# Graph attention: sums kept in PSUM over a block, masks for four steps, some queries gathered

### Which function is being tuned?

```python
q = (x @ Wq + bq).reshape(n, H, C)
k = (x @ Wk + bk).reshape(n, H, C)
v = (x @ Wv + bv).reshape(n, H, C)
e = (edge_attr @ We).reshape(-1, H, C)
kj = k[src] + e
vj = v[src] + e
logits = jnp.einsum('ehc,ehc->eh', q[dst], kj) / np.sqrt(C)
m = jax.lax.stop_gradient(jax.ops.segment_max(logits, dst, num_segments=n))
ex = jnp.exp(logits - m[dst])
denom = jax.ops.segment_sum(ex, dst, num_segments=n)
a = ex / (denom[dst] + 1e-16)
agg = jax.ops.segment_sum(vj * a[:, :, None], dst, num_segments=n)
return agg.reshape(n, H * C) + x @ Ws + bs
```

### Which lines change?

A step's product is now added in PSUM to the sums of its block (`start=False`); a bank is swapped when the block changes. ScalarE copies the running sum to `acc` after every step, in place of the addition of VectorE. A matmul of one column with zeros on the unused bank goes before each sum. The masks are made by VectorE, four steps in one instruction. ScalarE makes the 0/1 matrices for the queries, of three or two steps of each four; for three steps of eight the query rows are gathered by GpSimd from a table in HBM, which the node passes store. The addition of keys and values is split in two. Gather buffers go from 6 to 5.

```diff
-    NV, NG, NE, R = LAG + 4, 6, 6, 4
+    NV, NG, NE, R = LAG + 4, 5, 5, 4
+    BY_GATHER = (3, 6, 7)
+    PICKED = (0, 1, 2, 4, 5)
...
@ GpSimd
-                    if i % QUAD == 2:
-                        pick_rows(i // QUAD)
...
+                    if i % 8 in BY_GATHER:
+                        v = BY_GATHER.index(i % 8)
+                        if i >= 8:
+                            e.wait_ge(dots_done, i - 7)
+                        e.indirect_dma_start(out=q_got_rows[:, v, :], out_offset=None,
+                                             **rows_of(q_rows, k["target"][:, i:i + 1])).then_inc(q_got[v], 16)
...
@ TensorE
                 def query(i):
                     rows = k["q"][:, bass.ds(chosen.at(i), D)]
+                    if i % 8 not in PICKED:
+                        return
...
+                def clear(at):
+                    e.matmul(sums[:, bass.ds(at + 508, 1)], nought[0:1, :], nought[0:1, 0:1], start=True, stop=True)
+
                 def sum_up(n):
...
+                        e.wait_ge(taken, n)
+                        clear(512 - bank)
+                    bank = banks.at(n)
+                    e.wait_ge(masked, n // QUAD + 1)
                     e.wait_ge(weighed, n + 1)
-                    e.matmul(sums[n % 2][:, 0:VALS], mask[:, n % R, :], vals[:, n % R, :],
-                             start=True, stop=True).then_inc(summed, 1)
+                    if n % BATCH == 0 and n:
+                        e.wait_ge(rescaled, n // BATCH)
+                    e.matmul(sums[:, bass.ds(bank, VALS)], mask[:, n % (2 * QUAD), :], vals[:, n % R, :],
+                             start=False, stop=True, skip_group_check=True).then_inc(summed, 1)
...
@ VectorE
-                    e.tensor_tensor(kvj[:, ka:va + 1:va - ka, :, 0:C],
-                                    kv[:, i % NG, :].rearrange("p (t d) -> p t d", t=2).rearrange(by_head_kv, h=H),
-                                    pe_e[i % 2][:, 0:D].unsqueeze(1).to_broadcast([P, 2, D]).rearrange(by_head_kv, h=H),
-                                    ALU.add).then_inc(kvj_done, 1)
+                    e.tensor_tensor(kvj[:, i % 2, :, 0:C], kv[:, i % NG, 0:D].rearrange("p (h c) -> p h c", h=H),
+                                    pe_e[i % 2][:, 0:D].rearrange("p (h c) -> p h c", h=H), ALU.add).then_inc(kj_done, 1)
...
+                    e.tensor_tensor(kvj[:, 2 + i % NV, :, 0:C], kv[:, i % NG, D:].rearrange("p (h c) -> p h c", h=H),
+                                    pe_e[i % 2][:, 0:D].rearrange("p (h c) -> p h c", h=H), ALU.add).then_inc(vj_done, 1)
...
-                    e.tensor_tensor(rows, rows, sums[n % 2][:, 0:VALS], ALU.add).then_inc(added, 1)
+                def make_masks(c):
+                    if c >= 2:
+                        e.wait_ge(summed, (c - 1) * QUAD)
+                    at = c % 2 * QUAD
+                    e.tensor_tensor(mask[:, at:at + QUAD, :], k["iota"][:].unsqueeze(1).to_broadcast([P, QUAD, P]),
+                                    k["local"][:, c * QUAD:(c + 1) * QUAD].unsqueeze(2).to_broadcast([P, QUAD, P]),
+                                    ALU.is_equal).then_inc(masked, 1)
+
+                def rescale_sums(n):
+                    j = n // BATCH
+                    by_node = sums[:, bass.ds(banks.only(n - 1), VALS)].rearrange("p (h c) -> p h c", h=H)
+                    e.wait_ge(factor_set, j)
+                    e.wait_ge(taken, n)
+                    e.tensor_tensor(by_node, by_node, rescale[:].unsqueeze(2).to_broadcast([P, H, HV]),
+                                    ALU.mult).then_inc(rescaled, 1)
...
@ ScalarE
-                        e.activation(apart[:, n % 2, :], k["iota"][:], ACT.Square, bias=k["local"][:, n:n + 1],
-                                     scale=-1.0).then_inc(apart_done, 1)
...
-                        e.activation(mask[:, n % R, :], apart[:, n % 2, :], ACT.Relu, bias=k["one"][:, 0:1],
-                                     scale=-1.0).then_inc(masked, 1)
+                def pick_rows(c):
+                    wide = (3, 2)[c % 2] * P
...
+                    e.activation(apart[:, 0:wide], spots[:, c // 2 % 2, c % 2 * QUAD * P:c % 2 * QUAD * P + wide], ACT.Square,
+                                 bias=k["own"][:, 0:1], scale=-1.0).then_inc(apart_done, 1)
...
+                    e.activation(pick[:, c % 2, 0:wide], apart[:, 0:wide], ACT.Relu, bias=k["one"][:, 0:1],
+                                 scale=-1.0).then_inc(picked, 1)
...
+                def take(n):
+                    rows, bank = acc[:, bass.ds(where.at(n), VALS)], sums[:, bass.ds(banks.at(n), VALS)]
+                    e.wait_ge(summed, n + 1)
+                    if n:
+                        e.wait_ge(taken, n)
+                    e.activation(rows, bank, ACT.Copy).then_inc(taken, 1)
```

More of the change, by code:

```diff
@@ L98, in at, with only @@
         return self.e.snap(self.regs[i % 4], min_val=0, max_val=self.most)
+    def only(self, i):
+        self.e.load(self.regs[0], self.row[:, i:i + 1])
+        return self.e.snap(self.regs[0], min_val=0, max_val=self.most)
 def tables(nc, keep, t, s, pens, locals16, singles):
@@ L116, in tables @@
     local = sb("local", [P, S])
[L117 to L120, removed]
+    target = sb("target", [P, S], I32)
+    numbers = keep.enter_context(nc.sbuf_tensor("numbers", [97, S], I32))
+    tile_row, acc_row, q_row, bank_row = (numbers[at:at + 1, :] for at in (0, 32, 64, 96))
+    k.update(tile_row=tile_row, acc_row=acc_row, q_row=q_row, bank_row=bank_row)
     goes_on = sb("goes_on", [1, s.batches])
     acc = sb("acc", [P, B * VALS])
-    sb("q", [P, B * D])
+    q = sb("q", [P, B * D])
+    weight = k["weight"] = q[:, 0:S]
     one = sb("one", [P, 1])
@@ L146, in tables @@
         past_by = ph.sb("past_by", [P, G, B])
-        quad = ph.sb("quad", [P, 4, G])
+        quad = ph.sb("quad", [P, 5, G])
+        filled = ph.sb("filled", [P, B])
+        past_filled = ph.sb("past_filled", [P, G, B])
+        rank = ph.sb("rank", [1, S], I32)
         moved = ph.sb("moved", [P, G])
@@ L315, in _ @@
                 e.tensor_scalar(quad[:, 2, :], before[:], float(B - 1), None, ALU.min).then_inc(quad_set, 1)
+                e.tensor_scalar(filled[:], count[:], 0.0, None, ALU.is_gt).then_inc(reckoned, 1)
                 e.tensor_scalar(base[:], before[:], float(B - 1), float(-P), ALU.min, ALU.mult).then_inc(reckoned, 1)
-                e.wait_ge(reckoned, 22)
+                e.wait_ge(reckoned, 23)
+                e.tensor_tensor(past_filled[:, :, 0:B - 1], past[:, :, 0:B - 1],
+                                filled[:, 0:B - 1].unsqueeze(1).to_broadcast([P, G, B - 1]), ALU.mult).then_inc(reckoned, 1)
+                e.wait_ge(reckoned, 24)
+                e.tensor_reduce(quad[:, 4, :], past_filled[:, :, 0:B - 1], AXIS.X, ALU.add).then_inc(quad_set, 1)
                 for g in range(G):
@@ L324, in _ @@
                     e.tensor_scalar(loc16[:, g, :], dst[:, g, :], base[:, g:g + 1], None, ALU.add).then_inc(located, 1)
+                    e.tensor_scalar(inside[:, g, :], dst[:, g, :], float(s.rows - 1), None, ALU.min).then_inc(located, 1)
                     e.tensor_tensor(pen[:, g, :], dst[:, g, 1:P], dst[:, g, 0:P - 1], ALU.not_equal).then_inc(penned, 1)
@@ L331, in _ @@
                     e.tensor_copy(src[:, g * P:(g + 1) * P], turned_src[g % 2][:, 0:P]).then_inc(src_taken, 1)
+                    e.tensor_copy(target[:, g * P:(g + 1) * P], turned_src[g % 2][:, P:2 * P]).then_inc(src_taken, 1)
                 e.wait_ge(quad_turned, 1)
-                e.tensor_copy(quad_rows[:], quad_up[0:4 * G, 0:P]).then_inc(quad_down, 1)
+                e.tensor_copy(quad_rows[:], quad_up[0:5 * G, 0:P]).then_inc(quad_down, 1)
                 e.wait_ge(quads_got, 16)
+                e.tensor_copy(rank[:], quads[:, 4, :]).then_inc(ranked, 1)
+                e.wait_ge(ranked, 1)
+                e.tensor_scalar(rank[:], rank[:], 1, None, ALU.bitwise_and).then_inc(ranked, 1)
+                e.wait_ge(ranked, 2)
+                e.tensor_scalar(bank_row, rank[:], 512.0, None, ALU.mult)
                 e.memset(link[:], 0.0).then_inc(linked, 1)
@@ L609, in store @@
     def store(self, e, b):
+        e.wait_ge(self.added[1], b + 1)
+        e.dma_start(self.q_table[b * P:(b + 1) * P, :], self.k["q"][:, b * D:(b + 1) * D]).then_inc(self.q_stored, 16)
         e.wait_ge(self.added[0], b + 1)
@@ L983, in edge_pass_attention @@
         vals = ph.sb("vals", [P, R, VALS])
-        mask = ph.sb("mask", [P, R, P])
-        apart = ph.sb("apart", [P, 2, P])
+        mask = ph.sb("mask", [P, 2 * QUAD, P])
+        apart = ph.sb("apart", [P, QUAD * P])
+        q_got_rows = ph.sb("q_got_rows", [P, len(BY_GATHER), D])
+        nought = ph.sb("nought", [1, P], BF16)
         spots = ph.sb("spots", [P, 2, CH * P], BF16)
@@ L996, in edge_pass_attention @@
         flat = small[:, 2 * RW:2 * RW + P]
-        factor = [bank[:, 3 * P:3 * P + H] for bank in sums]
+        factor = pe_q[1][:, D:D + H]
```

(128 more changed lines are left out.)

94 lines of the change are left out of this document (42 added, 52 removed).

### Where does the old version spend its time?

The page is one execution under the profiler, slowest core; times in us unless marked ns, Lnnn a source line. Parts: engine busy times, 40 slices in busy tenths (PEclk is TensorE's granted clock), DMA queues, the critical chain, the costliest instruction groups (busy, mean ns, idle before and its releaser), DMA issues. The chain is left out here.

```text
span 5218.0 us, 107747 instructions
## 1 busy us (share of the span) xinstructions
PE 4464.4 (86%) x17898; PEld 3250.8 (62%) x17898; DVE 4234.8 (81%) x21714; ACT 2962.9 (57%) x10810; POOL 3147.3 (60%) x3046
## 2 busy tenths in 40 slices
PE   3777777779899999999999988899999999999980
PEld 1333333335577777777777764577777777777760
DVE  5555555558799999999999976699999999999978
ACT  0000000013178888888888882088888888888882
POOL 5777777740466666666666640566666666666640
PEclk9777777779999999999999988899999999999985
DMA  2444444445676676767766744667766767666744
GB/s 72 117 117 118 118 119 118 118 123 167 187 215 207 206 209 206 211 205 212 209 207 204 212 146 136 199 207 207 211 205 203 212 207 212 205 209 208 215 123 148
DMA packets 590059, 930.04 MB, mean 178 GB/s; under 512 B 95971, under 2 KB 415465, under 8 KB 589398
## 3 DMA queue, kind: packets, MB, share of 16 engines
q0 software_dynamic: 173760, 546.82, 35.6%
q1 hardware_dynamic: 415638, 376.34, 23.7%
HBM read 851.46 MB, written 71.34 MB: 177 GB/s over the span
## 5 line engine op out<-in xcount | busy, mean ns | idle before, releaser
L1108 POOL DMA_INDIRECT e_kv<-kv,src x1664 | 1621.1, 974 | 697.0 <-issue 320.9
L1354 ACT ACTIVATE e_vals<-e_kvj,e_ex 128x65 f32<-128x65 f32 x6656 | 1750.2, 334 | 0.0
L1169 PE MATMUL e_sum<-e_vals,e_mask 128*128 128x260 f32 x3328 | 1076.2, 406 | 204.8 <-ACT e_vals L1354 204.5
L1213 DVE TENSOR_TENSOR e_kvj<-e_kv,e_e 128x512 f32<-128x512 f32 x1664 | 1125.6, 676 | 73.2 <-DMA e_kv<-kv,src 30.5
L1223 DVE CUSTOM_DVE_ANT_0 e_kvj<-e_kvj,e_q 128x64 f32<-128x64 f32 x6656 | 1076.3, 218 | 67.8 <-PE e_q L1130 6.9
L1120 PE MATMUL e_e<-e_we,e_ea 112*128 112x256 f32 x3328 | 1010.2, 384 | 34.3 <-DMA e_ea<-attr_tiles 16.5
L1130 PE MATMUL e_q<-q,e_pick 128*128 x3328 | 1001.8, 382 | 32.9 <-POOL e_pick L1098 32.5
L1121 PE MATMUL e_e<-e_we,e_ea 112*128 112x256 f32 x3328 | 992.4, 380 | 0.0
L466 PE MATMUL e_sum<-e_x,e_mask 128*128 128x256 f32 x1664 | 737.5, 546 | 266.5 <-DMA e_x<-x_rows,src 175.6
L454 POOL DMA_INDIRECT e_x<-x_rows,src x832 | 787.8, 947 | 274.7 <-issue 148.1
L1098 POOL TENSOR_SCALAR e_pick<-e_spots,own 128x512 f32<-128x512 bf16 x416 | 657.9, 1582 | 442.4 <-DMA e_spots<-locals 434.8
(11 more groups left out here) (201 smaller groups left out, 3152.2 us busy)
## 6 DMA issues: line engine op xcount, KB each, us to landing
e_ea<-attr_tiles SPq DMA_DIRECT2D x1664, 112.0 KB
e_spots<-locals SPq DMA_DIRECT2D x208, 256.0 KB, 4.9
e_kv<-kv,src POOLq DMA_INDIRECT x1664
kv<-n_proj_rows SPq DMA_DIRECT2D x98, 256.0 KB
e_x<-x_rows,src POOLq DMA_INDIRECT x832
n_x<-x_rows SPq DMA_DIRECT2D x98, 128.0 KB, 2.2
e_block_cols<-cols SPq DMA_DIRECT2D x98, 128.0 KB
skip<-e_block_rows SPq DMA_DIRECT2D x98, 128.0 KB
```

The lines of the kernel that those rows point to most:

```text
L1108: e.indirect_dma_start(out=kv[:, u, :], out_offset=None, **rows_of(kv_rows, k["src"][:, i:i + 1])).then_inc(kv_got[u], 16)
L1169: e.matmul(sums[n % 2][:, 0:VALS], mask[:, n % R, :], vals[:, n % R, :], start=True, stop=True).then_inc(summed, 1)
L1213: e.tensor_tensor(kvj[:, ka:va + 1:va - ka, :, 0:C], kv[:, i % NG, :].rearrange("p (t d) -> p t d", t=2).rearrange(by_head_kv, h=H), pe_e[ ...
L1354: by_weight = e.activation(vals[:, n % R, h * HV:(h + 1) * HV], kvj[:, 2 + n % NV, h, :], ACT.Copy, scale=ex[:, b % 2, h, r:r + 1])
```

### How long did it take before?

| | whole span, busy us | instruction in the window | mean of one, ns |
|---|---|---|---|
| TensorE | 4464.4 (86%) | sum of a step, 2 records | 394 each |
| VectorE | 4234.8 (81%) | one dot product of a head | 218 |
| ScalarE | 2962.9 (57%) | mask, first and second activation | 386, 401 |
| GpSimd | 3147.3 (60%) | 0/1 matrix for four steps | 1606 |

### What was predicted before the run?

TensorE and VectorE were taken to share the limit in the attention passes; 2.07 us a step falling to 1.98 to 2.0, about 0.09 us over 1664 steps, gave 5070 us, 8 times in 10 between 4890 and 5290 us.

### What happened to the run time?

The kernel now needs 7.4% more time.

The kernel after takes 5597.25 us (median of 8 runs, 5583.69 to 5611.08), the kernel before 5214.12 us beside it. The ratio is 1.074, with a 95% interval of 1.0726 to 1.0754: 383 us slower. The profiled execution has a span of 5598.0 us.

What follows compares the result with a forecast made beforehand.

Steps and rivals of the forecast that it cites:

- VectorE's relief: VectorE in the attention passes: loses a 0.42 us addition, gains 0.17 and 0.17; net -0.08 to -0.12 us a step.
- TensorE's work thus hardly changes, near 1.94 us: TensorE's work per attention step: fewer query products and a new zeroing matmul nearly cancel, leaving idle time and delays to win.
- three saved query products in eight: TensorE in the attention passes: a query product occupies 0.43 us start to start; dropping three in eight saves 0.16 us.
- one zeroing matmul in each step: TensorE before each sum: may take 0.15 us, judged from two tiny transposes that stretch the distance from 0.43 to 0.74 us.
- GpSimd and the DMA engines: Attention passes: GpSimd's gathers rise from 1.65 to some 1.75 us a step, still under the step; DMA 0.70 to roughly 0.8.
- The named way to end slower: Each sum waits for ScalarE's previous copy; TensorE idles 0.2 us a step more, about 5350 us; slower overall had chance 0.27.
- The gain that was forecast, 144 us: Whole kernel: steps of 1.98 to 2.0 us in place of 2.07, about 150 us over 1664 steps; faster had chance 0.68.

### Why was the prediction wrong?

The measured loss has one main cause: the sums that grow in PSUM gave TensorE new work between two products (a zeroing matmul, and loads of the bank number into registers), on the engine that already set the pace. With the zeroing matmul and the register loads of the bank number taken out of the new kernel it went from 5597 to 5305 us (alone they gave 180 and 195 us). With the loads of target numbers moved four steps up as well, it took 5082 us, and with only that move 5501 us. So the two cost 292 to 419 us, depending on how late those loads are, against 383 us lost. The bank number was taken out of the registers of ScalarE and VectorE in the same edit, so a part of its share may be theirs. The zeroing matmul alone, put into the kernel before, took it from 5215 to 5385 us.

Point by point:

- **VectorE's relief.** The prediction said that two half additions cost 0.17 us more, a mask for four steps 0.17 us a step, and that the saved addition of 0.42 us leaves a net of 0.08 to 0.12 us. Measured were 0.415 and 0.413 us for the halves against 0.675, and 0.682 us for four masks. The terms held: the durations of additions, dot products and masks add up to 2.30 us a step before and 2.18 us after. Busy time, which counts overlapping stretches once, fell from 1.91 to 1.71 us a step (1296.31 us over 677 steps, 1063.01 us over 620, from 1600 to 3000 us). It bought nothing, as VectorE then waited for TensorE.
- **The step that failed: "TensorE's work thus hardly changes, near 1.94 us".** The prediction set three saved query products in eight against one zeroing matmul in each step. The saved query products are worth 0.16 us a step, and that held (0.44 us each, three in eight). The zeroing matmul was priced at 0.15 us, half of what two tiny transposes add ahead of a sum. Where the sum is ready it takes about 0.31 us: 0.10 ahead of it (0.53 for 0.43), 0.11 to the sum, and 0.10 more from the sum to the next product (0.54 for 0.44), as the weights of the sum are no longer loaded ahead of it. That last part stood in the trace before, one row behind those that the prediction used: the sum behind the transposes starts at 2521.95 us and the next product at 2522.49, 0.54 us later. Averaged over all steps it is 0.06 us, as 31% of the sums before had that distance already. Halving was wrong too: ahead of the sum two tiny transposes cost 0.31 us (0.53, 0.08 and 0.13 for 0.43) and the one zeroing matmul 0.21, not half.
- **The term that was left out.** The bank number comes from a register, and every fourth step loads four of them between the zeroing matmul and the sum. The distance there was 0.267 us on average and 0.111 us with the number written into the instructions, 0.156 us a step. The same edit also spared ScalarE and VectorE their loads of bank numbers, but this distance is TensorE's own. Together TensorE's side is -0.16 + 0.31 + 0.16 = +0.31 us a step (0.27 with the average of 0.06), where the prediction had nothing. Of it 0.23 us a step arrived (383 us over 1664 steps). The old waits for weighed values went at the same time, from 205.8 to 9.1 us in the two passes, and new ones for ScalarE's copy and for late loads came; how these add up to the 0.23 us is not shown.
- **GpSimd and the DMA engines.** The prediction had them under the step, and they were: GpSimd's largest idle time is its wait for free buffers, and the DMA engines were busy 72% of the window. Roughly 80% was forecast, for a shorter step; the variant with two banks in turn and early loads has 83% from 1600 to 3000 us.
- **The named way to end slower.** It said that a sum must wait for ScalarE's copy of the sum before, for 0.2 us a step and 5350 us (by its own terms 0.2 us over 1664 steps on top of 5070 us is 5400 us). This wait is real but smaller: with the other costs out, one bank in place of two took 5082 against 4999 us, 83 us or 0.05 us a step, while 292 to 419 us came from the matmul and the registers. The side was the one feared, the mechanism mostly another.
- **What nobody priced: the late loads.** The 0/1 matrices moved from GpSimd to ScalarE, and with them the wait for their input. On GpSimd this wait was long (213.4 us from 1450 to 3150 us), and little of it reached the others: TensorE waited 8.7 us for the 0/1 matrices there, and VectorE 0.2 us for gathered rows. ScalarE also weighs values and copies sums in program order, and TensorE needs both at once. Moved up four steps, the loads gave 96 us in the new kernel, 223 us in the one without zeroing matmul and registers, and 243 us with two banks in turn. A part of that is clock: with two banks and late loads the granted clock was 0.97 from 1450 to 3050 us, down to 0.50 during and behind a wait of TensorE of 6.4 us, and with early loads 1.00 from 1600 to 3000 us; an estimate of the most that it cost is 48 us a pass (3% of 1,600 us), of 118 us that early loads saved there. In the kernel as it was measured ScalarE waited less for these loads (25.2 us from 1450 to 3050 us, against 71.7 us with two banks), as TensorE's steps were longer.

The gain that was forecast, 144 us, was not in the rest of the change by itself: with neither zeroing matmul nor register and two banks in turn it took 5242 us, 27 us more than the kernel before. Only with early loads did it take 4999 us, 213 us under its kernel before. This variant leaves out the growing of the sums, so it shows a bound of the schedule and not a finished kernel. What early loads bring in the kernel before was not tried. How a block's sums could be kept without a matmul in each step was not tried.

### What carries over to other kernels?

Price an instruction on the busiest engine by the distance between the starts of its neighbours with and without it, up to the instruction after next: a tiny matmul costs its own slot and also the hidden weight load of the one behind it. A register load between two dependent instructions of a full engine is work of that engine; a fixed address took it away here, and putting the load ahead of the wait was not tried. When a task moves to another engine, look at what it waits for: a wait that cost little in one queue (213.4 us on GpSimd, 8.7 us of it felt by TensorE) stops everything behind it in the new one, and a long stop of TensorE can lower its granted clock as well.

### What was not expected of the hardware?

A matmul of one column and one row, with a weight load of 0.09 us, lengthened the way from the product ahead of the sum to the product behind it by 0.30 us on TensorE (0.873 to 1.175 us at the median, in the kernel before without and with it) at the granted clock of 1.00. A load of four registers from SBUF took 332 ns on TensorE's sequencer and 343 ns on VectorE's; on ScalarE's it took 482 ns in the kernel with two such loads in four steps and 307 ns in those with a single load, for which no run shows the reason. Savings did not add up: 180 and 195 us alone, 292 us together, and 419 us together once the late loads of the target numbers were out of the way.
